# Attention projections with integer weights and block scales applied to the sums

### What does this kernel compute?

```python
GS = 128
WBITS = 4
ZERO = float(2 ** (WBITS - 1))
...
def _dequant_matmul(x, qw, scales):
    w = (qw.astype(jnp.float32) - ZERO) * jnp.repeat(scales, GS, axis=0)
    return x @ w
...
q = _dequant_matmul(hidden_states, qw_q, scales_q).reshape(b, s, NH, HD).transpose(0, 2, 1, 3)
k = _dequant_matmul(hidden_states, qw_k, scales_k).reshape(b, s, NKV, HD).transpose(0, 2, 1, 3)
v = _dequant_matmul(hidden_states, qw_v, scales_v).reshape(b, s, NKV, HD).transpose(0, 2, 1, 3)
...
scores = jnp.einsum('bhqd,bhkd->bhqk', q, k) / math.sqrt(HD)
...
return _dequant_matmul(ctx, qw_o, scales_o)
```

### What does the change do?

The query, key and value weights are kept as integers (less 8) in one fp32r tile each, cast on GpSimd, with no remainder; the four blocks of 128 input rows go into separate sums of two matmuls each, and the block's scale, which has become a column with one value per output row, is multiplied into the sum as it leaves PSUM: the first block by ScalarE, the other three by VectorE, which also adds. The keys and values of the next group are projected a block per step in the first four units of a group, and the queries three units ahead, a block per step. The sine product and the remainder of the queries, and the sine product and the sum of the keys, move from VectorE to GpSimd. Score tiles of 640 columns are split 320 and 320 instead of 512 and 256. The output weights are handled as before; the output tiles are placed at other steps. The first norm and the start are rearranged.

```diff
-        kv_parts = [al.sbuf_shared(n, [P, KT, HD], [P, H]) for n in ("wk_hi", "wk_lo", "wv_hi", "wv_lo")]
-        q_parts = [[al.sbuf_shared(f"wq_{n}{h}", [P, KT, HD], [P, H]) for n in ("hi", "lo")] for h in range(HPG)]
-        (wk_hi, wk_lo, wv_hi, wv_lo), kv_places = [x[0] for x in kv_parts], [x[1] for x in kv_parts]
-        wq_hi, wq_lo = [x[0][0] for x in q_parts], [x[1][0] for x in q_parts]
-        q_places = [[part[1] for x in q_parts[h:h + 2] for part in x] for h in (0, 2)]
+        (wk, wk_place), (wv, wv_place) = (al.sbuf_shared(n, [P, KT, HD], [P, H]) for n in ("wk", "wv"))
+        q_parts = [al.sbuf_shared(f"wq{h}", [P, KT, HD], [P, H]) for h in range(HPG)]
+        wq, q_places = [x[0] for x in q_parts], [x[1] for x in q_parts]
...
+        s_cols = sbuf("s_cols", [P, KT, NKV * JOBS])
...
+        KV_BANK = [ps[:, 1, :], ps[:, 3, :]]
+        START_BANK = [ps[:, 0, :], ps[:, 1, :], ps[:, 2, :], ps[:, 6, :]]
...
+JOBS_AT = {2: (("Q", 0), ("K", 0)), 3: (("Q", 1),), 4: (("O", 0), ("O", 1)), 5: (("O", 2), ("O", 3)),
+           6: (("Q", 2), ("V", 0)), 7: (("Q", 3),)}
+LATER = {"Q": 1, "K": 2, "V": 2, "O": 0}
+def jobs_at(g, u):
+    return [(g + LATER[kind], kind, h) for kind, h in JOBS_AT.get(u, ()) if g + LATER[kind] < NKV]
...
+            def cast(job):
+                number = JOBS_LIST.index(job)
+                g, kind, h = job
+                slot = number % 2
+                pool.wait_ge(w_loaded[slot], 16 * (number // 2 + 1))
+                if kind == "Q":
+                    w = wq[h]
+                    if g:
+                        pool.wait_ge(q_quarter, (g * UNITS - HPG + h + 1) * KT)
+                else:
+                    w, last = (wk, NB) if kind == "K" else (wv, 2 * NB)
+                    if g:
+                        pool.wait_ge(kv_quarter, ((g - 1) * 2 * NB + last) * KT)
+                pool.tensor_scalar(w[:, :, :].rearrange("p t n -> p (t n)"), w_int[:, slot, :], -ZERO, None,
+                                   ALU.add).then_inc(w_cast, 1)
...
-            def w_lo(number, k, slot):
-                hi, lo = w_parts(k)
-                pool.wait_ge(w_hi_done, number + 1)
-                pool.tensor_tensor(lo, w_full[:, slot, :], f32(hi), ALU.subtract).then_inc(w_lo_done, 1)
...
+            def q_sin_part(w, k_before):
+                pool.wait_ge(q_swapped, w + 1)
+                if k_before:
+                    pool.wait_ge(k_roped, k_before)
+                if w:
+                    pool.wait_ge(q_roped, w)
+                pool.tensor_tensor(sined, swapped[:, :], sinT[:, q_columns(w)], ALU.mult).then_inc(q_sin, 1)
+            def q_add(w):
+                pool.wait_ge(q_sin, w + 1)
+                pool.wait_ge(q_cos, w + 1)
+                if w:
+                    pool.wait_ge(q_lo_done, w)
                 pool.tensor_tensor(roped[:, :], cosed, sined, ALU.add).then_inc(q_roped, 1)
...
+            def q_lo_part(w):
+                pool.wait_ge(q_hi_done, w + 1)
+                pool.tensor_tensor(qT_lo[:, w % 2, :], roped[:, :], f32(qT_hi[:, w % 2, :]),
+                                   ALU.subtract).then_inc(q_lo_done, 1)
...
-            def w_hi(number, k, slot):
-                act.wait_ge(w_dequant, number + 1)
-                act.copy(w_parts(k)[0], w_full[:, slot, :]).then_inc(w_hi_done, 1)
...
+            def q_first_part(w, bank):
+                act.wait_ge(q_quarter, w * KT + 1)
+                if w >= 2:
+                    act.wait_ge(q_cos, w - 1)
+                act.activation(q_raw[:, w % 2, :], bank, ACT.Copy, scale=q_scale(w, 0)).then_inc(q_first, 1)
+            def kv_first_part(g, item, bank):
+                act.wait_ge(kv_quarter, (g * 2 * NB + item) * KT + 1)
+                if g and item < NB:
+                    act.wait_ge(k_lo_done, g * NB)
+                act.activation(kv_raw(item), bank, ACT.Copy, scale=kv_scale(g, item, 0)).then_inc(kv_first, 1)
...
-            def dequant(g, k, number, slot, count):
-                dve.wait_ge(w_loaded[slot], count * 32)
-                if not (isinstance(number, int) and number < 2):
-                    dve.wait_ge(w_lo_done, number - 1)
...
+            def q_sum(w, kt, bank):
+                dve.wait_ge(q_quarter, w * KT + kt + 1)
+                wait_q_part(dve, w, kt - 1)
+                dve.scalar_tensor_tensor(out=q_raw[:, w % 2, :], in0=bank, scalar=q_scale(w, kt), in1=q_raw[:, w % 2, :],
+                                         op0=ALU.mult, op1=ALU.add).then_inc(q_sums, 1)
+            def kv_sum(g, item, kt, bank):
+                dve.wait_ge(kv_quarter, (g * 2 * NB + item) * KT + kt + 1)
+                wait_kv_part(dve, g, item, kt - 1)
+                dve.scalar_tensor_tensor(out=kv_raw(item), in0=bank, scalar=kv_scale(g, item, kt), in1=kv_raw(item),
+                                         op0=ALU.mult, op1=ALU.add).then_inc(kv_sums, 1)
...
+            def start_kv(item):
+                for kt in range(1, KT):
+                    kv_sum(0, item, kt, START_BANK[kt])
+            def start_q(w):
+                for kt in range(1, KT):
+                    q_sum(w, kt, START_BANK[kt])
...
-            def projected(out, w_hi, w_lo, b, tiles=range(KT)):
-                c = slice(b * QB, (b + 1) * QB)
-                for kt in tiles:
-                    pe.matmul(out, w_hi[:, kt, :], hT_hi[:, kt, c], start=(kt == 0), stop=False)
-                    pe.matmul(out, w_hi[:, kt, :], hT_lo[:, kt, c], start=False, stop=False)
-                    mm = pe.matmul(out, w_lo[:, kt, :], hT_hi[:, kt, c], start=False, stop=(kt == KT - 1))
-                return mm
...
+            def quarter(out, w, b, kt, done):
+                c = half_columns(b)
+                pe.matmul(out, w[:, kt, :], hT_hi[:, kt, c], start=True, stop=False)
+                pe.matmul(out, w[:, kt, :], hT_lo[:, kt, c], start=False, stop=True).then_inc(done, 1)
...
-                for c0 in range(0, width, 512):
-                    c = slice(c0, c0 + max(NSMALL, min(512, width - c0)))
-                    pe.matmul(out[:, c], qT_hi[:, u % 2, q], kT_hi[:, c], start=True, stop=False)
-                    pe.matmul(out[:, c], qT_hi[:, u % 2, q], kT_lo[:, c], start=False, stop=False)
-                    pe.matmul(out[:, c], qT_lo[:, u % 2, q], kT_hi[:, c], start=False, stop=(c0 + 512 < width))
...
+                chunks, per_bank = split_scores(n)
+                for k, (c0, c1) in enumerate(chunks):
+                    out, c, last = ps[:, 2 * (n % 2) + k, 0:c1 - c0], slice(c0, c1), k == len(chunks) - 1
+                    pe.matmul(out, qT_hi[:, unit % 2, q], kT_hi[:, c], start=True, stop=False)
+                    pe.matmul(out, qT_hi[:, unit % 2, q], kT_lo[:, c], start=False, stop=False)
+                    pe.matmul(out, qT_lo[:, unit % 2, q], kT_hi[:, c], start=False, stop=not last)
...
+        def split_scores(n):
+            width = (first_tile(n) + 1) * P
+            if width <= 512:
+                return [(0, max(width, NSMALL))], width
+            if width == 640:
+                return [(0, 320), (320, 640)], 320
+            return [(0, 512), (512, width)], 512
...
-            def keys(g):
-                for half in range(NB):
-                    projected(KEYS[half], wk_hi, wk_lo, half).then_inc(k_proj, 1)
-            def values(g, half):
-                if half == 0 and not (isinstance(g, int) and g == 0):
-                    pe.wait_ge(probs_ready, g * TILES)
-                projected(VALUES[half], wv_hi, wv_lo, half).then_inc(v_proj, 1)
...
+            start = [("KV", 0), ("Q", 0), ("KV", 1), ("Q", 1), ("KV", 2), ("Q", 2), ("KV", 3)]
+            for k, (kind, number) in enumerate(start):
+                if kind == "Q":
+                    w, b, done = wq[number], 0, q_quarter
+                    wait_weight(pe, (0, "Q", number))
                 else:
...
+                    w, b, done = (wk, wv)[number // NB], number % NB, kv_quarter
+                    wait_weight(pe, (0, "KV"[number // NB], 0))
+                if number == 1 and kind == "KV":
+                    pieces(1)
+                for kt in range(KT):
+                    if k == 0:
+                        wait_piece(kt)
+                        if kt == 2:
+                            pe.wait_ge(mod1_copied, 2)
+                        if kt == 3:
+                            pe.wait_ge(s_copied, KT)
+                    if (kind, number) == ("KV", 1):
+                        wait_piece(KT + kt)
+                    start_wait(start, k, kt)
+                    quarter(START_BANK[kt], w, b, kt, done)
...
+            for n in range(NT):
+                g, u, t, unit = place(n)
+                boundary = n % TILES == TILES - 1
+                if not boundary:
+                    scores(n + 1)
+                w = unit + AHEAD_Q
+                if w < NU:
+                    if n - 1 in outs:
+                        pe.wait_ge(out_added, outs_upto(n - 1))
```

(177 more changed lines are left out.)

1250 lines of the change are left out of this document (601 added, 649 removed).

### Where does the old version spend its time?

How to read it: one execution, slowest core, us unless ns; L and a number is a source line. 1 busy time by engine, 2 the same in 40 slices (tenths; PEclk the granted TensorE clock), 3 DMA queues, 4 the chain that set the end, 5 groups by cost and what they waited for, 6 DMA issues and landing times. The chain is left out here.

```text
span 1382.4 us, 19348 instructions
## 1 busy us (share of the span) xinstructions
PE 1287.6 (93%) x7480; PEld 1083.9 (78%) x7480; DVE 834.9 (60%) x1427; ACT 684.2 (49%) x1464; POOL 315.5 (23%) x244
## 2 busy tenths in 40 slices
PE   2899999999999999999999999999999799889998
PEld 1678877888788878887888788887888587768786
DVE  6566646764676558555756576647655865564444
ACT  2566445654565456544745474637463454323221
POOL 2333212321232013211411141204220223130200
PEclk9999999999999999999999999999999899899999
DMA  5211101210021002100210022002112210112222
GB/s 201 77 46 62 46 1 42 67 46 1 17 92 31 16 16 78 45 16 16 74 49 17 1 77 62 16 1 77 46 31 77 77 31 0 55 57 70 68 72 93
DMA packets 34554, 67.96 MB, mean 49 GB/s; under 512 B 3744, under 2 KB 4000, under 8 KB 34464
## 3 DMA queue, kind: packets, MB, share of 16 engines
q1 hardware_dynamic: 34464, 66.73, 15.3%
HBM read 64.62 MB, written 2.10 MB: 48 GB/s over the span
## 5 line engine op out<-in xcount | busy, mean ns | idle before, releaser
L526 ACT CAST pT_hi<-ps 128x512 fp32r<-128x512 f32 (+3 forms) x384 | 172.6, 485 | 188.1 <-PE ps L953 186.6
L689 DVE TENSOR_TENSOR pT_lo<-ps,pT_hi 128x512 fp32r<-128x512 f32 (+3 forms) x384 | 200.7, 550 | 52.1 <-ACT pT_hi L526 51.2
L598 ACT ACTIVATE probs<-ps,neg_max 128x256 f32<-128x256 f32 (+7 forms) x256 | 192.8, 753 | 25.2 <-DVE neg_max L852 25.1
L979 PE MATMUL ps<-pT_hi,v_hi 128*128 128x256 f32 x640 | 191.8, 300 | 5.6 <-DVE pT_lo L689 4.7
L852 DVE TENSOR_REDUCE neg_max<-ps 128x1 f32<-128x256 f32 (+7 forms) x256 | 190.1, 743 | 3.8 <-PE ps L943 3.3
L980 PE MATMUL ps<-pT_lo,v_hi 128*128 128x256 f32 x640 | 181.5, 284 | 0.0
L981 PE MATMUL ps<-pT_hi,v_lo 128*128 128x256 f32 x640 | 181.4, 283 | 0.0
L953 PE MATMUL ps<-ident,probs 128*128 128x128 f32 x1152 | 170.4, 275 | 11.2 <-DVE pT_lo L689 10.7
L449 POOL TENSOR_TENSOR roped<-gates 128x512 f32<-128x512 f32 x64 | 83.0, 1297 | 425.3 <-DVE gates L653 425.3
L939 PE MATMUL ps<-kT_hi,qT_hi 128*128 128x512 f32 (+2 forms) x384 | 155.5, 405 | 20.5 <-ACT probs L598 17.3
L953 PEld LDWEIGHTS ps<-ident,probs 128*128 128x128 f32 x1152 | 139.0, 141 | 38.9 <-issue 7.9
(11 more groups left out here) (190 smaller groups left out, 2711.3 us busy)
## 6 DMA issues: line engine op xcount, KB each, us to landing
w_int<-in_wjobs SPq DMA_DIRECT2D x80, 256.0 KB, 2.6
w_scale<-in_sjobs SPq DMA_DIRECT2D x80, 256.0 KB, 3.3
raw<-in_ffn SPq DMA_DIRECT2D x28, 384.0 KB, 3.1
pT_hi_place<-in_x SPq DMA_DIRECT2D x3, 1024.0 KB, 5.8
out<-acc SPq DMA_DIRECT2D x8, 256.0 KB, 3.0
ctx_hi_place<-in_wmod SPq DMA_DIRECT2D x1, 1024.0 KB, 8.0
ctx_lo_place<-in_wmod SPq DMA_DIRECT2D x1, 1024.0 KB, 10.2
wk_hi_place<-in_wmod SPq DMA_DIRECT2D x4, 256.0 KB, 2.8
```

What stands on the lines that cost most here:

```text
L526: act.copy(turned_parts(n, j0, nj)[0], chunk(bank_of("T", c), nj)).then_inc(turn_hi, 1)
L598: act.activation(probs[:, n % 2, 0:width], SCORES[n % 2][:, 0:width], ACT.Exp, bias=neg_max[:, n % 2:n % 2 + 1], scale=-1.0, accum_out=row ...
L689: dve.tensor_tensor(lo, chunk(bank_of("T", c), nj), f32(hi), ALU.subtract).then_inc(turn_lo, 1)
L979: pe.matmul(CTX[:, c], v_hi[:, j, :], pT_hi[:, at, c], start=(j == 0), stop=False)
```

### How fast was the old version?

| | before |
|---|---|
| time, median of 3 runs | 1383.31 us (1382.96 to 1385.25) |
| time of the profiled execution | 1384.34 us |
| span of its trace | 1382.4 us |
| TensorE busy | 1287.6 us (93%), 7480 matmuls |
| VectorE busy | 834.9 us (60%) |
| ScalarE busy | 684.2 us (49%) |
| GpSimd busy | 315.5 us (23%) |
| mean granted TensorE clock | 0.988 |

### What was expected?

TensorE was taken to set the attention part's pace, as long as VectorE keeps up. The terms summed as 1383 - 84 - 5 - 10 + 12 + 6 = 1302 us, with a range of 1278 to 1330.

### Faster or slower?

Run time stayed within half a per cent, down by 0.46%.

The changed kernel takes 1377.49 us (median of 5 runs, 1377.22 to 1379.35), against 1383.49 us for the kernel before in the same runs: a ratio of 0.9954 (95% interval 0.994 to 0.9969). It is 6 us faster, where 81 us were forecast.

A forecast was written before the change was run, and what follows sets the result against it.

The forecast's parts named there:

- The stage between groups: Between groups TensorE idles at most 5.5 us a group; half of seven of these was counted back, as 10 us.
- stays under TensorE over a group: In the group loop, VectorE's work was claimed to stay below TensorE's despite 288 new sums out of PSUM.
- The allowance of 12 us: In each group's first four units, carrying both kinds of sums, waits of the one projection bank: 12 us added.
- 55 us more work for VectorE: VectorE's 288 sums out of PSUM against 208 operations leaving it, at 0.69 us each: 55 us more.
- Time falls with TensorE's work.: In the attention part TensorE, busy 154.5 of 160 us, sets the pace as long as VectorE keeps up.
- the third product: Weight remainder by rounded activations in query, key and value projections: 256 + 64 + 64 matmuls removed, 84 us off.
- The start: At the kernel's start 21 sums follow one another on VectorE, costing some 6 us more.
- The 5 us for narrower score tiles: In the score matmuls, 96 times 128 fewer columns, worth some 58 ns each, together 5 us off.
- The slower outcome: Every loop step waits for the projection bank's sum: 265 us of waits, time 1460 us; chance of slower 0.05.

### Why was the prediction wrong?

The forecast was 1302 us; the change gave 1377.5 us. It came out 6 us faster, where 81 us had been forecast: the direction held, the size did not. The main cause: most of what was taken from TensorE came back as waiting for VectorE's new scaled sums, and as a slower clock behind these waits. TensorE waited 57.9 us in all for query sums (37.4 us before the next query block, 20.5 us before an output tile in the same bank). Its idle time rose from 94.8 to 144.6 us, and the mean granted clock fell from 0.988 to 0.970. Edits of the changed kernel show it: with two of VectorE's instructions moved behind the query sum at the group boundaries it took 1345.6 us, and with the sums also done on 64 of their 512 columns 1296.1 us.

That the last figure is near the forecast is partly luck. With the short sums VectorE is busy 767.2 us, less than the 834.9 us before the change, so more was taken away than the sums had added.

Three steps of the prediction failed. What each lacked adds up to more than the 75 us by which the forecast missed, so they overlap, and none is a share of the whole.

- **The stage between groups.** The forecast took 10 us off, because the stage where keys and values were projected alone was gone. (Half of seven idle times of 5.5 us, as it was reckoned, would have been 19 us; the slip is small beside what follows.) In place of that stage came an ordering fault that it did not look for. At the last tile of each group VectorE had the remainders of the next keys, which wait for ScalarE, ahead of the query sum that TensorE needs. TensorE stood idle for 4.3 us at each of seven boundaries, and its granted clock then fell, to 0.66 of full speed over the 5 us behind one of them and 0.50 behind another. Moving the two remainders behind the sum, and nothing else, brought the time to 1345.6 us, 32 less, and the clock stayed at 1.00 at six of the seven boundaries. The first step that failed is this term.
- **VectorE "stays under TensorE over a group".** The forecast allowed 12 us in the loop for waits on the sums. The statement is true of the average, and the average is not what counts: VectorE is busy 67% of the span after the change, yet sums on 64 columns took off 55 us from the changed kernel and 50 from the one with the boundary mended. In the latter, 35 us came off with the short sums in the first four units of groups alone, where query sums and key or value sums come together, and 12 with those in the other units alone; that is about as the number of sums goes. The allowance of 12 us was the mis-sized term. One bank holds a query block until VectorE has come to it, and VectorE's order also carries the minimum and the remainders for which TensorE waits next; no run had a second bank, so the hand-over of the bank and VectorE's time are not told apart. The forecast's count of 55 us more work for VectorE was right for the exchange (213.4 us of sums came in, 158.4 us of other work went), but VectorE's busy time rose by 82 us. The 80 cosine products of queries and keys, whose inputs now both lie in SBUF, took 90.5 us instead of 55.1, because many began while GpSimd was busy with work that the change had given it.
- **"Time falls with TensorE's work."** The forecast took the full 84 us of the third product off the time. This failed even without any new sum. With the third product left out of the kernel before, and nothing else changed, the time fell by 41 us, not 84; TensorE's busy time fell by 74, and its waits for the exponentials and for the remainders of the probabilities grew from 36.9 to 64.4 us. Putting a third matmul back into the changed kernel cost 43 us, at 67 us of busy time. A busy time of 154.5 in 160 us was read as the limit, but the other engines' round trip was close behind. The Trainium skill's "Perfetto Trace Analysis", section "Identifying the Most-Contended Engine", says that the busy share of matmuls is not a good measure of how close TensorE is to its limit, and names the share of weight loads, beside the rate of useful arithmetic, to be used instead. Here TensorE shows 93% by matmuls and 78% by weight loads before the change; with the third product left out it shows 90% and 76%, so the weight loads left room, but did not show that half of the gain would be lost.
- **The smaller terms.** The start was to cost 6 us more, and it ended 2 us sooner: the first row minimum begins at 61.2 us, 63.4 before. The sums there do cost about what was allowed, since with all sums on 64 columns it begins at 55.8 us; the rest of the rearranged start gained more than that. The 5 us for narrower score tiles are not settled: with the old split the changed kernel took 1381.5 us, an interval that overlaps the change's. The slower outcome that was named, 1460 us with a wait in every step, was mis-added: the 265 us of waits given for it, with the other terms, make 1555 us.

What stays open is what limits the step of the kernel before when the third product is gone. Moving 88 us of VectorE's work there to GpSimd made it 38 us slower, through a new wait for GpSimd at each group, and so does not separate VectorE's load from the length of the round trip.

### What carries over to other kernels?

Before work is taken from the busiest engine, look at what ends last in a step once that engine is shorter: here half of the 84 us of removed matmuls was lost to waits even where nothing else was changed. When an accumulation is split into parts that leave PSUM one by one, price the hand-over of the bank, and look at what the evicting engine has to do ahead of it in its order, above all where two stages meet: seven pauses of 4.3 us cost 32 us, and moving two instructions removed them. Engines loaded to two thirds are not free, and neither is moving their work. With the boundary mended, giving the queries' cosine products to GpSimd gained 6.5 us; in the kernel before without the third product, giving it the queries' sine products and remainders lost 38 us. In both, another engine then waited for GpSimd. Leaving the cosine products on VectorE, but one tile earlier, gained 7.3 us.

### What did the runs show of the hardware?

A VectorE product of 128x512 with both inputs in SBUF took 679 to 686 ns alone, or when a GpSimd instruction began during it, and 879 to 1622 ns when it began while a GpSimd instruction was under way (31 of 64). Issued one tile earlier it took 701 ns in the mean instead of 1075. The scaled sums, with one input in PSUM, stayed between 732 and 752 ns, also the 166 of 288 that ran beside a GpSimd instruction. The Trainium skill's "SBUF — State Buffer", section "Who interferes with whom", says that a VectorE instruction with two SBUF inputs contends with a GpSimd instruction that reads SBUF, and that one with at most one such input does not, outside modes that use two ports. The trace agrees with both.

After TensorE's pauses of 4.3 us at the group boundaries the granted clock was 0.66 and 0.50 in two 5 us windows behind boundaries. With the two instructions moved, pauses for this sum were at most 0.8 us, and the clock was 1.00 around six of the seven boundaries and 0.66 in 5 us behind the last.
